# A fused scan and expert layer: a third PSUM bank for the up products, the norm products in one burst, and a tanh sigmoid

**Profiler page.** One profiled execution on the slowest core, in us unless ns is written; L12 is line 12 of the kernel. 1 busy time (PEld: TensorE's weight loads), 2 busy tenths in 40 slices (PEclk: granted clock), 3 DMA queues, 4 the chain that ended last, 5 costly groups with the idle time before them and its releaser, 6 DMA issues.

```text
span 548.3 us, 7923 instructions
## 1 busy us (share of the span) xinstructions
PE 490.6 (89%) x1668; PEld 275.3 (50%) x1668; DVE 483.6 (88%) x1150; ACT 467.7 (85%) x922; POOL 472.2 (86%) x439
## 2 busy tenths in 40 slices
PE   2149699999899989999899989999899998999996
PEld 1025355564455544555455644565455644555552
DVE  3549699899999999999998999999999999989994
ACT  2768699898997999888998989889998989989872
POOL 2389989997899979999899978999799978979762
PEclk9999989999999999999999999999999999999999
DMA  8947776899768997898868897798868978788951
GB/s 200 308 158 266 252 262 204 303 336 304 267 223 306 304 312 220 264 364 298 284 204 308 328 320 230 236 366 273 305 216 264 375 290 271 233 308 332 375 186 39
DMA packets 65649, 149.32 MB, mean 272 GB/s; under 512 B 14048, under 2 KB 31040, under 8 KB 65600
## 3 DMA queue, kind: packets, MB, share of 16 engines
q1 hardware_dynamic: 63728, 147.07, 78.9%
q10 hardware_dynamic: 1872, 1.75, 1.0%
HBM read 143.03 MB, written 5.77 MB: 271 GB/s over the span
## 4 chain that ended last, share of the span: by engine, by line
POOL 44%; issue 25%; PE 14%; DVE 13%; DMA 2%; POOLq 1%; ACT 0%; SPq 0%; DVEq 0%; ACTq 0%
POOL yacc L552 16%; POOL bc_rows L543 8%; PE DN L1091 7%; POOL xn L449 4%; DVE g L837 3%; DVE relu L887 3%; DVE bc_rows L899 2%; PE U L1041 2%; PE U L1043 2%; PE U L1042 2%; DVE DC L947 2%; POOL xt L456 2%; POOL rstd L443 2%; POOL up_lo L515 1%; POOL rest L533 1%
## 5 line engine op out<-in xcount | busy, mean ns | idle before, releaser
L1091 PE MATMUL DN<-act,down 128*128 128x512 f32 x512 | 263.4, 597 | 1.4 <-ACT act L721 1.4
L721 ACT ACTIVATE act<-relu 128x512 f32<-128x512 f32 x272 | 169.0, 622 | 34.5 <-DVE relu L887 28.9
L887 DVE SCALAR_TENSOR_TENSOR relu<-U,gate_rows 128x512 f32<-128x512 f32 x256 | 173.9, 679 | 23.2 <-PE U L1043 10.0
L552 POOL TENSOR_TENSOR yacc<-yacc,bc_rows 128x512 f32<-128x512 f32 x120 | 154.0, 1283 | 40.2 <-DVE bc_rows L899 39.8
L1041 PE MATMUL U<-x_hi,up_hi 128*128 128x512 f32 x256 | 163.2, 638 | 23.3 <-DVE relu L887 22.1
L543 POOL TENSOR_TENSOR bc_rows<-dtx_all,bc_rows 128x512 f32<-128x512 f32 x128 | 164.8, 1288 | 0.4 <-DMA bc_rows<-bc_dram 0.4
L947 DVE TENSOR_TENSOR_SCAN DC<-DC,carry,bc_rows 128x512 f32<-128x512 f32 x96 | 123.0, 1281 | 0.0
L1091 PEld LDWEIGHTS DN<-act,down 128*128 128x128 f32 x512 | 95.9, 189 | 28.2 <-ACT act L721 5.9
L1041 PEld LDWEIGHTS U<-x_hi,up_hi 128*128 128x128 f32 x256 | 48.6, 190 | 109.2 <-DVE relu L887 77.7
L1043 PE MATMUL U<-x_hi,up_lo 128*128 128x512 f32 x256 | 102.0, 398 | 0.0
L1042 PE MATMUL U<-x_lo,up_hi 128*128 128x512 f32 x256 | 101.2, 395 | 0.0
(11 more groups left out here) (116 smaller groups left out, 491.9 us busy)
## 6 DMA issues: line engine op xcount, KB each, us to landing
bc_rows<-bc_dram SPq DMA_DIRECT2D x128, 512.0 KB, 5.8
gate_rows<-gate_dram SPq DMA_DIRECT2D x128, 512.0 KB, 5.6
xs<-in_L_attn_x SPq DMA_DIRECT2D x8, 256.0 KB, 5.3
down<-in_L_ffn_down_w SPq DMA_DIRECT2D x8, 256.0 KB, 4.9
xr<-in_L_attn_x SPq DMA_DIRECT2D x8, 256.0 KB, 9.1
rest_kept_dram<-rest SPq DMA_DIRECT2D x8, 256.0 KB, 6.4
out<-res SPq DMA_DIRECT2D x8, 256.0 KB, 4.4
dtx_all<-in_L_ffn_up_w SPq DMA_DIRECT2D x3, 512.0 KB, 5.9
```

The source lines that it names most:

```text
L552: g.tensor_tensor(yacc[:, c % 2, :], yacc[:, c % 2, :], c_rows[:, (c * N + n) % BUFS, :], ALU.add).then_inc(yacc_done, 1)
L721: a.activation(act_at(c, slot), relu[:, slot % 2, :], ACT.Square).then_inc(sq_done, 1)
L887: v.scalar_tensor_tensor(out=relu[:, slot % 2, :], in0=U[slot % 2][:, :], scalar=0.0, in1=gate_rows[:, k // 2 % SBUFS, slot % 2, :], op0=A ...
L1091: mm(DN[:, :], w, act_at(c, slot), start=slot == 0, stop=slot == SLOTS - 1).then_inc(down_done, 1)
```

**Timings so far.**

| | before |
|---|---|
| median of 3 runs | 550.53 us (550.15 to 550.84) |
| the profiled execution, its span | 550.03 us, 548.3 us |
| TensorE matmul busy | 490.6 us (89%) |
| VectorE busy | 483.6 us (88%) |
| GpSimd busy | 472.2 us (86%) |
| ScalarE busy | 467.7 us (85%) |
| mean DMA rate | 272 GB/s |

**Reference program.**

```python
xn = layernorm(x)                                   # x: 2 x 2048 x 128
# scan: N = 16 states for each of 128 channels
dt = soft_clamp(softplus(xn @ Wdt.T + bdt), 0.001, 0.1, 0.5)
B, C = xn @ WB.T, xn @ WC.T
dA = exp(soft_clamp(dt[..., None] * A, -8.0, 8.0, 0.5))
h = dA_t * h + dt_t * B_t * x_t                     # at each of 2048 steps
h = h * min(20 / (norm(h) + 1e-8), 1)
y = sum(h * C_t) + Dp * x_t
# experts: top 8 of 64, from the best 4 of 8 groups
scores = sigmoid(xn @ router_w.T)
sfc = scores + correction_bias                      # used for the choice alone
tw = 2.5 * scores[chosen] / (sum(scores[chosen]) + 1e-20)
routed = sum_e combine[:, e] * (relu(xn @ up[e])**2 @ down[e])
shared = relu(xn @ shared_up)**2 @ shared_down
out = x + y + routed + shared
```

**Modification.** The bank GR becomes a third bank U; relu gets three buffers, the squares five, and down products follow four slots behind. All 16 norm products of a chunk are made together in slot 2 of the next chunk, in M, and their maximum is taken by VectorE in slot 3. VectorE makes the sum of DN and `Dp * x` in slot 4, where ScalarE copied DN and GpSimd made three additions and a product; GpSimd adds `yacc` once. The normalisation moves from GpSimd to ScalarE. The sigmoid becomes `0.5 * (1 + tanh(z/2))`: VectorE's reciprocals go, and it makes the biased scores from the tanh. The softplus becomes ln(1 + exp(z)) of a z clipped at 20.

```diff
-    LAG = 3
-    ABUFS = 4
-    NB = 4
+    LAG = 4
+    ABUFS = 5
+    UBUFS = 3
+    HBUFS = N + 1
-        U = [bank("U0"), bank("U1")]
+        U = [bank("U0"), bank("U1"), bank("U2")]
-        GR = bank("GR")
...
# GpSimd
-                    for k in range(KB):
-                        i = g.tensor_scalar(xn[:, k, :], xs[:, k, :], mv[:, k, 0:1], rstd[:, k:k + 1],
-                                            ALU.subtract, ALU.mult)
-                    g.tensor_tensor(poly[:, :], poly[:, :], zpos[:, :], ALU.add).then_inc(sp_ready, 1)
-                    g.tensor_tensor(rest[:, par(pc)], xt[:, :], dp[:, 0:1].broadcast_to([P, CT]),
-                    g.tensor_tensor(ot[:, :], ot[:, :], zt[:, :], ALU.add).then_inc(ot_ready, 1)
-                g.tensor_tensor(rest[:, par(c)], rest[:, par(c)], zt[:, :], ALU.add).then_inc(rest_done, 1)
+                    g.tensor_scalar(sig2[:, :, :], th[:, :, :], ABOVE_MINUS_ONE, 1.0, ALU.max, ALU.add).then_inc(sig_ready, 1)
...
# ScalarE
+                    for k in range(KB):
+                        i = a.activation(xn[:, k, :], xs[:, k, :], ACT.Identity, scale=rstd[:, k:k + 1], bias=shift[:, k:k + 1])
-                    a.activation(logit[0:E, :], M[0:E, :], ACT.Copy).then_inc(lg_copied, 1)
-                    a.activation(wexp[:, :], zt[:, :], ACT.Abs).then_inc(act_prep, 1)
-                    a.activation(zpos[:, :], zt[:, :], ACT.Relu).then_inc(zpos_ready, 1)
-            a.activation(zt[:, :], DN[:, :], ACT.Copy).then_inc(dn_copied, 1)
+                    a.activation(th[:, :, :].rearrange("p k e -> p (k e)"), M[:, 0:KB * E], ACT.Tanh,
...
# VectorE
-                    i = v.reciprocal(sig[:, k, :], sig1[:, k, :])
+                    v.scalar_tensor_tensor(out=sfc[:, :, :], in0=th[:, :, :], scalar=0.5,
+                                           in1=cbiash[:, :].unsqueeze(1).broadcast_to([P, KB, E]),
+            def rest_sum(c):
+                dve.wait_ge(down_done, (c + 1) * SLOTS)
+                wait(dve, ot_ready, c)
+                wait(dve, rest_kept, 16 * c)
+                v.scalar_tensor_tensor(out=rest[:, :], in0=xt[:, par(c)], scalar=dp[:, 0:1], in1=DN[:, :],
+                                       op0=ALU.mult, op1=ALU.add).then_inc(rest_done, 1)
+                    if slot == 3 and not first:
+                        norms(c - 1)
+                    if slot == LAG and not first:
+                        rest_sum(c - 1)
-                    if slot == 5 and not first:
-                        norms(c - 1)
...
# TensorE
+                        wait(pe, gmax_done, pc - 1)          # slot 4, ahead of the transposes into M
+            def norms(c):
+                for n in range(N):
+                    pe.wait_ge(hsq_done, c * N + n + 1)
+                    q = 32 * (n % 4)
+                    mm(M[q:q + 32, :], ones_bf[:, :], hsq_at(c, n), start=n < 4, stop=n >= N - 4).then_inc(norm_done, 1)
-                    wait_read(pe, c, slot - 2)
+                    wait_read(pe, c, slot - UBUFS)
-                    if slot > 2 * NB + 2 and slot % (2 * NB) == 4:
-                        norms(c, slot // (2 * NB) - 1)
+                    if slot == 2 and not first:
+                        norms(c - 1)
+                    if slot == LAG:
+                        down_mm(c, 0)
```

More of the change, by code:

```diff
@@ L40 @@
 DT_MID, DT_HALF = (0.1 + 0.001) / 2, (0.1 - 0.001) / 2
+Z_TOP = 20.0
+ABOVE_MINUS_ONE = -1.0 + 2.0 ** -24
 def layer_program(nc, x_in, wdt_in, bdt_in, wb_in, wc_in, alog_in, dp_in, rw_in, cbias_in,
@@ L113, in layer_program @@
         bc_all = sb("bc_all", [E + 2 * N, CT])
+        logit = bc_all[0:E, :]
         bc_again = up_hi[0:2 * N, :].bitcast(F32)
         x_hi, x_lo = sb("x_hi", [P, 2 * CT], F32R), sb("x_lo", [P, 2 * CT], F32R)
-        rest = sb("rest", [P, 2 * CT])
+        rest = sb("rest", [P, CT])
         gate = sb("gate", [E, CT])
@@ L123, in layer_program @@
         stats, mv = sb("stats", [P, KB, 6]), sb("mv", [P, KB, 2])
[L124 to L128, removed]
+        vare, rstd, shift = sb("vare", [P, KB]), sb("rstd", [P, KB]), sb("shift", [P, KB])
+        xt = sb("xt", [P, 2 * CT])
+        zt, soft = sb("zt", [P, CT]), sb("soft", [P, CT])
+        th, sig2, sfc = sb("th", [P, KB, E]), sb("sig2", [P, KB, E]), sb("sfc", [P, KB, E])
         g8 = sb("g8", [P, KB * G, EG])
@@ L134, in layer_program @@
         wsum, wroot = sb("wsum", [P, KB]), sb("wroot", [P, KB])
-        sig1, root, rootq = sb("sig1", [P, KB, E]), sb("root", [P, KB, E]), sb("rootq", [P, KB, E])
+        inv, root, root2 = sb("inv", [P, KB, E]), sb("root", [P, KB, E]), sb("root2", [P, KB, E])
         cc = sb("cc", [P, KB, E])
-        relu, act = sb("relu", [P, 2, CT]), sb("act", [P, ABUFS, CT])
+        relu, act = sb("relu", [P, UBUFS, CT]), sb("act", [P, ABUFS, CT])
         gate_rows = sb("gate_rows", [P, SBUFS, 2, CT])
@@ L150, in layer_program @@
         gmt, flag = sb("gmt", [1, 1]), sb("flag", [1, 1], I32)
-        colb = sb("colb", [2 * N, 2, P])
+        colb = act[0:2 * N, 0, 0:2 * P].rearrange("p (b k) -> p b k", b=2)
         ones = relu[:, 0, 0:P]
-        bcs, hs, da = (relu[:, 1, o:o + 2 * w].rearrange("p (b n) -> p b n", b=2)
-                       for o, w in ((0, 2 * N), (128, N), (192, N)))
-        junk, ss, nrm, scl = sb("junk", [P, 2, N]), sb("ss", [P, 2]), sb("nrm", [P, 2]), sb("scl", [P, 2])
+        bcs, hs, da, junk = (relu[:, 1, o:o + 2 * w].rearrange("p (b n) -> p b n", b=2)
+                       for o, w in ((0, 2 * N), (128, N), (192, N), (256, N)))
+        ss, nrm, scl = sb("ss", [P, 2]), sb("nrm", [P, 2]), sb("scl", [P, 2])
         PARTS = [(0, P), (1, E + 2 * N)]
@@ L181, in layer_program @@
         alog = dt_all[:, 1024:1024 + N]
-        th = dt_all[:, 1088:1088 + N]
+        tha = dt_all[:, 1088:1088 + N]
         ea = dt_all[:, 1152:1152 + N]
@@ L252, in act_at, with u_at, relu_at, hsq_at @@
             return act[:, (c * SLOTS + slot) % ABUFS, :]
+        def u_at(c, slot):
+            return U[(c * SLOTS + slot) % UBUFS][:, :]
+        def relu_at(c, slot):
+            return relu[:, (c * SLOTS + slot) % UBUFS, :]
+        def hsq_at(c, n):
+            return hsq[:, (c * N + n) % HBUFS, :]
         def state_bank(c, n):
@@ L268, in layer_program @@
         TAKEN = -3.0e38
-        POOL_PREP = 6
+        POOL_PREP = 12
         class Chain:
@@ L328, in store_rest @@
                 alone(sp)
-                sp.dma_start(kept[:, sl(c)], rest[:, par(c)]).then_inc(rest_kept, 16)
+                sp.dma_start(kept[:, sl(c)], rest[:, :]).then_inc(rest_kept, 16)
             def store_result(c):
@@ L409, in _ @@
                 with sp.Fori(0, NCH) as c:
-                    sp.dma_start(rest[:, 0:CT], kept[:, sl(c)]).then_inc(s_rest, 16)
+                    sp.dma_start(rest[:, :], kept[:, sl(c)]).then_inc(s_rest, 16)
                     sp.dma_start(xr[:, :, :], x_chunk(c)).then_inc(s_xr, 16)
@@ L442, in prep @@
                     chain.wait(True)
[L443 to L447, removed]
-                    for k in range(KB):
-                        i = g.tensor_scalar(xn[:, k, :], xs[:, k, :], mv[:, k, 0:1], rstd[:, k:k + 1],
-                                            ALU.subtract, ALU.mult)
-                    i.then_inc(xn_ready, 1)
+                    chain.then(g.tensor_scalar(shift[:, :], mv[:, :, 0], -1.0, None, ALU.mult))
+                    chain.then(g.tensor_tensor(rstd[:, :], vare[:, :], halves[:, :], ALU.pow))
+                    chain.wait(True)
+                    g.tensor_tensor(shift[:, :], shift[:, :], rstd[:, :], ALU.mult).then_inc(rstd_ready, 1)
                 if slot == 5:
@@ L454, in prep @@
                     pool.wait_ge(xhi_ready, pc + 1)
+                    if pc > 1:
+                        pool.wait_ge(rest_done, pc - 1)
                     alone(pool)
-                    chain.then(g.tensor_tensor(xt[:, :], x_hi[:, par(pc)].bitcast(F32),
+                    chain.then(g.tensor_tensor(xt[:, par(pc)], x_hi[:, par(pc)].bitcast(F32),
                                                x_lo[:, par(pc)].bitcast(F32), ALU.add))
-                if slot == 17:
-                    pool.wait_ge(zpos_ready, pc + 1)
-                    pool.wait_ge(log_done, pc + 1)
-                    g.tensor_tensor(poly[:, :], poly[:, :], zpos[:, :], ALU.add).then_inc(sp_ready, 1)
+                if slot == 12:
+                    pool.wait_ge(sig_tanh, pc + 1)
+                    g.tensor_scalar(sig2[:, :, :], th[:, :, :], ABOVE_MINUS_ONE, 1.0, ALU.max, ALU.add).then_inc(sig_ready, 1)
                 if slot == 18:
@@ L470, in prep @@
                 if slot == 19:
-                    pool.wait_ge(rootq_ready, 2 * pc + 1)
-                    pool.wait_ge(sig_one, pc + 1)
-                    g.tensor_tensor(rootq[:, :, :], rootq[:, :, :], sig1[:, :, :], ALU.mult).then_inc(roots_done, 1)
+                    pool.wait_ge(inv_ready, pc + 1)
+                    pool.wait_ge(sig_ready, pc + 1)
```

(161 more changed lines are left out.)

93 lines of the change are left out of this document (28 added, 65 removed).

**Predicted.** Bound by VectorE's coupling with the other engines, no single engine; 1.7 + 1.0 - 0.3 = 2.4 us a chunk, times eight about 19 us, less 1 at the end, gives 532 us, range 521 to 543.

**After the run.** Run time went down by 0.9%.

The change takes the time from 550.34 to 545.31 us (545.19 to 545.71), a ratio of 0.991 with an interval of 0.9897 to 0.9922: shorter by 0.9%, where 532 us were forecast and 521 to 543 allowed. The profiled execution has a span of 543.4 us, against 548.3.

A forecast was written before the change was run, and what follows sets the result against it.

The forecast's parts named there:

- the third bank: VectorE's waits for U and the square, 2.1 us a chunk: three buffers on either side remove 1.7 us.
- VectorE's lighter work: On VectorE, four reciprocals (2.07 us a chunk) leave, a score sum and a rest sum come: 1.0 us less.
- the burst: Start of a chunk: sixteen norm products, about 1.6 us, closely followed by VectorE's reduction, cost 0.3 us of new stall.
- the end of the kernel: Sixteen products stand before the last four down products, costing 1 us once.
- GpSimd's lighter load: GpSimd loses the normalisation, 3.2 us a chunk, and more, and does not become the bound.

**Why the prediction was wrong: the steady chunks gained nothing.**

The prediction gave 532 us: 1.7 us a chunk gained by the third bank, 1.0 by VectorE's lighter work, 0.3 lost to the burst, and 1 us lost at the end of the kernel. Measured were 545.31 us for 550.34 before, and the main cause of the miss is that the saving was lost in the ring of engines, in which each waits for the next: a steady chunk took 63.34 us before and 63.41 after. The place that took what the bank gave is GpSimd's chain from the choice of groups to the combine weights. With three operations of the square root (2.36 us) left out of that chain, and its scale fitted, a steady chunk fell to 61.71 us and the time to 537.17. The chain as it stood in the kernel before, with two of the root's steps on ScalarE, was not tried in the kernel after.

**The third bank, 1.7 us a chunk: this step failed.** It took VectorE's waits for U and for the square as time that a buffer could give back. With the bank taken out again and the rest of the change kept, a steady chunk took 63.46 us for 63.41, and the whole kernel 547.44 for 545.31. VectorE's wait for U, the up products, comes up mostly in the last slot of a chunk (0.86 us there before, 0.87 after), where TensorE works back to back at about 1.56 us a slot, and the third buffer took nothing off it. The wait for ScalarE's square did go: counted from the chunk's first relu, VectorE begins the relu of slot 18 by 0.80 us sooner than before (0.06 with two banks). But in slot 22 it waits 0.89 us for GpSimd's product of the picked scores, and at slot 23 it is 0.26 us late. With the root shortened it is 0.74 us early there. What the third bank is worth beside a shorter chain was not tried.

**VectorE's lighter work, 1.0 us: it was smaller, and it was worth nothing.** VectorE's 56.1 to 56.2 us in 60 became 55.4 to 55.6; over a steady chunk that is about 0.6 us less. The four reciprocals left, the rest sum came with 735 ns and the score sum with 452; the mask of the picked experts rose from 285 to 493 (282 with the root shortened). Averaged over five chunks, VectorE's gated relu of slot 17 starts 33.71 us behind the chunk's first relu before and 33.72 after: the wait for the burst and the rest sum in slots 3 and 4 had put it back by up to 1.92 us, and the saving merely made that up.

**GpSimd's lighter load was counted as no bound, and one part of it was heavier: this step failed too.** The prediction counted GpSimd's total, which did fall, from 55 us in 60 to 50 or 51. It had no term for the slots between the choice of groups and the weights, where the root now takes 3.10 us of GpSimd in four operations, for 1.47 in two before. Around them VectorE and TensorE both wait for it now: 4.5 and 8.6 us in 300.

**The burst of norm products, 0.3 us a chunk: too small.** The products themselves were quicker than estimated, 1.04 us for sixteen and not 1.6. But VectorE's maximum stood one relu behind up products that TensorE finishes just ahead of the burst, and waited 1.02 us a chunk. With the maximum one slot later a steady chunk was 0.40 us shorter, and a wait of 0.63 us for U came instead.

**The end, 1 us: 2.2.** From the last chunk's second shared relu to the end the kernel takes 64.40 us for 62.24. No run was made to find out why.

**The start was not in the sum at all, and it made the whole gain.** The second shared relu of the first chunk comes 2.20 us sooner and the first chunk is 5.30 us shorter, mainly since VectorE no longer waits 4.49 us for the biased scores, a sum that stood behind GpSimd's splitting of weights and that VectorE now makes itself. With the sum put back on GpSimd in the kernel after, the first chunk took 67.24 us for 62.53 and the kernel 559.71 us. With the sum alone moved in the kernel before, the time was 552.19: VectorE's sum took 7.06 us there, beside GpSimd's work. What part of the 2.20 us belongs to which of the shorter preparations was not tried.

**What to carry to other kernels.**

Where engines in fixed order hand work round in a ring, read one chunk slot by slot and follow which engine each one waits for next: idle time that a buffer removes can come back at the next hand-over, as 0.80 us did here. Count an engine's work in the slots between two hand-overs and not over the kernel; GpSimd lost 4 to 5 us in 60 here and was yet late by 0.9 us at a place where the others need it. And look at the first chunk by itself: work done only there can make a stall that no later chunk shows.

**What was not expected of the hardware.**

A sum of 256 columns on VectorE, both inputs in SBUF, takes 416 ns in most chunks. Beside GpSimd's two-input operations in the first chunk it took 1.55 us in the kernel after, 7.06 with the sum alone moved in the kernel before, 6.74 with the root shortened, and 7.79 with the root shortened and the maximum moved. VectorE's timeline of the kernel with the short root alone, and GpSimd's of the same stretch:

```profile
51.32 6.74 DVE L783 SCALAR_TENSOR_TENSOR sfc<-th,cbiash 128x256 f32<-128x256 f32 x1
57.99 0.68 DVE L841 SCALAR_TENSOR_TENSOR relu<-U,gate_rows 128x512 f32<-128x512 f32 x1
```

```profile
51.44 1.28 POOL L529 TENSOR_TENSOR bc_rows<-dtx_all,bc_rows 128x512 f32<-128x512 f32 x1
52.67 2.67 POOL L509 TENSOR_TENSOR up_lo<-dt_all,up_hi 128x1024 fp32r<-128x1024 f32 x1
55.28 1.28 POOL L538 TENSOR_TENSOR yacc<-yacc,bc_rows 128x512 f32<-128x512 f32 x1
56.51 1.28 POOL L529 TENSOR_TENSOR bc_rows<-dtx_all,bc_rows 128x512 f32<-128x512 f32 x1
61.06 1.28 POOL L538 TENSOR_TENSOR yacc<-yacc,bc_rows 128x512 f32<-128x512 f32 x1 [3.27 <-DVE bc_rows L853]
```

The sum ends about 0.3 us behind the first moment in which GpSimd has nothing to do (57.79 us). The Trainium skill, SBUF — State Buffer, section SBUF: two separate sides, says that a VectorE instruction with two SBUF inputs and a GpSimd instruction that reads SBUF exclude each other, and that the one that comes second waits for the whole of the first. This trace agrees that they exclude each other, and goes further: the sum, begun at 51.32 us, was held through four whole GpSimd instructions in a row, from 51.44 to 57.79. In the kernel after it got through at the first seam, and the GpSimd operation behind it took 1.49 us for 1.28. So the time of one execution may hang on which of the two comes first. The executions of the kernel with the short root lie from 531.99 to 538.57 us, and those with two banks from 545.92, whose traced sum took 1.32 us, to 550.11; that the sum got through in the quick ones and not in the slow ones is likely, but only one execution of each kernel was traced.

In the first chunk of the kernel before, the granted clock fell where TensorE had stood still. Its first up product behind VectorE's wait of 4.49 us had itself waited 4.55; from 68 to 72 us the granted clock was 0.50, the lower of its two levels (1.2 GHz), and from 60 to 72 us it was 0.76 on the mean. In the kernel after the same stretch has 1.00. Before, then after:

```profile
60.00:72.00 12.00, 7.45 (x18) 4.36 (x17) 7.51 (x40) 6.61 (x15) 9.72 (x8) 0.76 0.87 290
```

```profile
60.00:72.00 12.00, 11.35 (x34) 5.85 (x33) 11.70 (x47) 10.70 (x20) 11.21 (x11) 1.00 0.93 319
```

The single up products behind that wait took 0.63 us for 0.39, so a part of the 5.30 us by which the first chunk became shorter is the clock, which no longer falls once that stop is gone.
